# A recurrence evaluated four steps at a time: filler products in the transitions, an earlier first quad, a last quad inside the linear steps

## What was changed

Five things are done. The two small layers move from behind the evaluation and from the second linear pass to the starts of the second and third fine passes, on PE, ScalarE and GpSimd, each followed by four products whose result is not used; ten such products are put ahead of each linear pass. On PE the first quad of the evaluation waits for the path states of that quad alone. The differences of neighbouring path states, four subtractions on VectorE, become products with the identity and its negative on PE (`back`). VectorE's and ScalarE's work on the last quad, from `less_c` on, is done piece by piece in the first linear pass, and `off_start` goes behind the first product of the evaluation. ScalarE's copies into `k_a` are cut in halves.

```diff
+        def four_back(n):
+            return back_bank[n][:, :].rearrange("p (k q j) -> p k q j", k=KT, q=QUAD)
...
 # ScalarE, preparation, fine_pass, evaluate, linear_pass
             for g in range(GROUPS):
-                by_key(kept.k_a[64:P, g, :], key_rows[64:P, :])
-                yield
+                for half in (slice(0, HALF_T), slice(HALF_T, T)):
+                    by_key(kept.k_a[64:P, g, half], key_rows[64:P, half])
+                    yield
...
-                if beside is not None:
+                if number and s == 0:
+                    layer(number - 1, (c_sig, kept.gate)[number - 1])
+                elif beside is not None:
                     next(beside, None)
+                    if number == 1 and s == last:
+                        next(beside, None)
...
-            for n in range(QUADS + 2):
+            for n in range(QUADS + 1):
...
-                if n == QUADS:
-                    layer(0, c_sig)
...
-                if l < STEPS:
+                if number == 0 and l == QUAD:
+                    scale_up(QUADS - 1)
+                elif l < STEPS:
                     next(beside, None)
...
 # VectorE, evaluate
-                if n == 0:
-                    for m in range(QUADS):
-                        V.tensor_tensor(quad(rest, m), quad(path, m), path[:, :, QUAD * m + 1:QUAD * (m + 1) + 1, :], ALU.subtract).then_inc(back_set, 1)
...
+            for n in range(QUADS):
+                dve.wait_ge(r4_set, n + 1)
+                V.tensor_tensor(rh_at[n % 2][:, :, :, :], quad(r_at, n), quad(path, n), ALU.mult).then_inc(rh4_set, 1)
                 if n == 0:
+                    off_start()
+                else:
+                    least(n - 1)
+                dve.wait_ge(rh4_hi_set, n + 1)
+                V.tensor_tensor(rh_lo_at[n % 2][:, :, :, :], rh_at[n % 2][:, :, :, :], rh_hi_at[n % 2][:, :, :, :], ALU.subtract).then_inc(rh4_lo_set, 1)
                 if n:
+                    for _ in remainders(n - 1):
+                        pass
...
+        def remainders(m):
...
+            dve.wait_ge(back_sum, m + 1)
+            dve.wait_ge(u_less_set, m + 1)
+            V.tensor_tensor(quad(rest, m), four_back(m), u_less[:, :, :, :], ALU.add).then_inc(rest_set, 1)
+            yield
...
 # VectorE, linear_pass, at the end of each step
+                if number == 0 and l == 0:
+                    least(QUADS - 1)
+                    beside = remainders(QUADS - 1)
+                elif number == 0:
+                    next(beside, None)
...
 # PE, fine_pass
+                if s == 0:
+                    if number == 1:
+                        pe.wait_ge(cond_in, COND)
+                        pe.wait_ge(h0_in, 16)
+                        layer(0, c1T, h0T)
+                    else:
+                        pe.wait_ge(layer_h, 1)
+                        layer(1, c2T, c_h)
+                    keep_warm(4, layer_bank[2 - number])
                 new = (lambda k: fine_t[:, k, :]) if s else (lambda k: start16[:, k, :].rearrange("p (j a) -> p a j", a=HALVES))
                 pe.wait_ge(fine_t_set, FINE * number + s)
...
 # PE, evaluate
+        def back(n):
+
+            for k in range(KT):
+                for ident, first in ((kept.ident16, QUAD * n), (kept.ident_less, QUAD * n + 1)):
+                    mm = MM(four_back(n)[:, k, :, :], ident[:, :], path[:, k, first:first + QUAD, :], start=(k == 0 and ident is kept.ident16), stop=True, skip_group_check=True)
+            return mm
...
-            pe.wait_ge(path_set, 1 + FINE)
+            pe.wait_ge(path_set, QUAD)
             for n in range(QUADS + 1):
+                if n == 1:
+                    pe.wait_ge(path_set, 1 + FINE)
...
+                if n == QUADS:
+                    pe.wait_ge(u4_set, QUADS)
+                    back(QUADS - 1).then_inc(back_sum, 1)
+                elif n < QUADS - 1:
+                    back(n).then_inc(back_sum, 1)
...
 # PE, linear_pass
-            if number:
-                pe.wait_ge(layer_h, 1)
-                layer(1, c2T, c_h)
+
+            keep_warm(10, r_bank[1])
+            if number == 0:
+                pe.wait_ge(rest_set, QUADS - 1)
             pe.wait_ge(off_start_set, number + 1)
```

More of the change, by code:

```diff
@@ L89, in build @@
         kept.ident = sb("ident", [P, P])
-        kept.ident16 = sb("ident16", [P, P], F16)
+        kept.ident16, kept.ident_less = sb("ident16", [P, P], F16), sb("ident_less", [P, P], F16)
         kept.big_ident, kept.ident_by_key = sb("big_ident", [P, P], F16), sb("ident_by_key", [P, P], F16)
@@ L280, in gru_phase @@
         "r4_sum", "u4_sum", "c4_sum", "r4_set", "u4_set", "c4_set", "c_sq_set"))
-    rh4_set, rh4_hi_set, rh4_lo_set, less_set, back_set, u_less_set, rest_set, rest_up_set, by_set = (sem(name) for name in (
-        "rh4_set", "rh4_hi_set", "rh4_lo_set", "less_set", "back_set", "u_less_set", "rest_set", "rest_up_set", "by_set"))
+    rh4_set, rh4_hi_set, rh4_lo_set, less_set, back_sum, u_less_set, rest_set, rest_up_set, by_set = (sem(name) for name in (
+        "rh4_set", "rh4_hi_set", "rh4_lo_set", "less_set", "back_sum", "u_less_set", "rest_set", "rest_up_set", "by_set"))
     off_start_set, off_sum, off_r_sum, off_u_sum, off_c_sum = (sem(name) for name in (
@@ L341, in gru_phase @@
     off_bank = [cand_bank, side_bank]
-    layer_bank = [side_bank, u_bank[1]]
+    layer_bank, back_bank = [cand_bank, side_bank], [cand_bank, side_bank, cand_bank, u_bank[1]]
     def off_at(n):
@@ L482, in run_pool @@
             step(G.tensor_scalar(kept.select[:, s, :], kept.ident16[:, :], kept.stripe_is[:, s:s + 1], None, ALU.mult))
+        pool.wait_ge(layer_act, 1)
+        G.tensor_tensor(c_h[:, :], c_sum[:, :], c_sig[:, :], ALU.mult).then_inc(layer_h, 1)
         for j, (raw, hi, lo) in enumerate(early):
@@ L486, in run_pool @@
         pool.sem_inc(early_split, 1)
+        pool.wait_ge(layer_act, 2)
+        step(G.tensor_scalar(kept.gate[:, :], kept.gate[:, :], 1.0, None, ALU.add))
         def history():
@@ L497, in history_from_path @@
             pool.wait_ge(path_set, 1 + FINE)
-            pool.wait_ge(layer_act, 1)
-            G.tensor_tensor(c_h[:, :], c_sum[:, :], c_sig[:, :], ALU.mult).then_inc(layer_h, 1)
             pool.wait_ge(off_r_set, 1)
@@ L511, in sizes @@
             step(G.tensor_tensor(miss_sq[:, 1, :, :], off_sq[:, :, :], off_sq[:, :, :], ALU.mult))
-            pool.wait_ge(layer_act, 2)
-            step(G.tensor_scalar(kept.gate[:, :], kept.gate[:, :], 1.0, None, ALU.add))
             for q in range(STEPS - 1):
@@ L642, in fine_pass, with scale_up @@
                     act.sem_inc(counted_up, -fine_number(number, last))
+        def scale_up(m):
+            act.wait_ge(rest_set, m + 1)
+            first = QUAD * m + 1
+            A(rest_up[:, :, first:first + QUAD, :], quad(rest, m), ACT.Copy, scale=UP).then_inc(rest_up_set, 1)
         def evaluate():
-            for n in range(QUADS + 2):
+            for n in range(QUADS + 1):
                 if n < QUADS:
@@ L664, in evaluate @@
                 if n >= 2:
-                    act.wait_ge(rest_set, n - 1)
-                    first = QUAD * (n - 2) + 1
-                    A(rest_up[:, :, first:first + QUAD, :], quad(rest, n - 2), ACT.Copy, scale=UP).then_inc(rest_up_set, 1)
-                if n == QUADS:
-                    layer(0, c_sig)
+                    scale_up(n - 2)
         def linear_pass(number, beside):
@@ L695, in one_pass @@
                 act.sem_inc(counted_up, -STEPS)
+        act.wait_ge(ident_in, 32)
+        A(kept.ident_less[:, :], kept.ident16[:, :], ACT.Copy, scale=-1.0)
         work = preparation()
@@ L701, in run_act @@
         linear_pass(0, work)
-        layer(1, kept.gate)
         linear_pass(1, work)
@@ L874, in third_pass, with off_start @@
             dve.sem_inc(c_set, -fine_number(PASSES - 1, last))
+        def off_start():
+            V.tensor_tensor(t32[:, :, :], next_t[:, :, 0:FINE_CHUNKS:HALVES], path[:, :, 0, :], ALU.subtract).then_inc(moved, 1)
+            dve.wait_ge(path_set, 1 + FINE)
+            V.tensor_tensor(gap[:, :, 0:CHUNKS - 1], path[:, :, STEPS, 0:CHUNKS - 1], path[:, :, 0, 1:CHUNKS], ALU.subtract).then_inc(moved, 1)
+            dve.wait_ge(moved, moves + 1)
+            V.tensor_scalar(rest_up[:, :, 0, :], t32[:, :, :], UP, None, ALU.mult).then_inc(off_start_set, 1)
@@ new lines, in least @@
+        def least(m):
+            dve.wait_ge(c4_set, m + 1)
+            if m:
+                dve.wait_ge(by_set, 3 * m)
+                dve.wait_ge(rest_set, m)
+            V.tensor_tensor(less_c[:, :, :, :], quad(path, m), c_at[m % 2][:, :, :, :], ALU.subtract).then_inc(less_set, 1)
+        def remainders(m):
+            dve.wait_ge(less_set, m + 1)
+            dve.wait_ge(u4_set, m + 1)
+            V.scalar_tensor_tensor(out=u_less[:, :, :, :], in0=quad(u_at, m), scalar=1.0, in1=less_c[:, :, :, :], op0=ALU.subtract, op1=ALU.mult).then_inc(u_less_set, 1)
```

(47 more changed lines are left out.)

## The program it belongs to

```python
def step(h, xt):
    gi = jax.nn.sigmoid(jnp.concatenate([xt, h], axis=-1) @ W + W_b)
    r, u = gi[:, :units], gi[:, units:]
    c = jnp.tanh(jnp.concatenate([xt, r * h], axis=-1) @ U + U_b)
    h_new = u * h + (1.0 - u) * c
    return (h_new, h_new)
_, hs = lax.scan(step, h0, jnp.swapaxes(x, 0, 1))
...
x = x + attention(hs)                      # 16 heads, causal
...
h = jax.nn.silu(q_pool @ W1.T + b1)        # the two small layers, from the
gate = jax.nn.sigmoid(h @ W2.T + b2)       # vector of conditions alone
...
x = x + ffn(x + a)                         # a: the gated transform of x; 8 experts, 2 used
```

## Where the time went without the edit

| what | value |
|---|---|
| profiled execution, its own time | 312.43 us |
| its span on the slowest core | 310.5 us |
| PE busy | 245.8 us, 79% |
| VectorE (DVE) busy | 215.7 us, 69% |
| ScalarE (ACT) busy | 172.3 us, 55% |
| GpSimd (POOL) busy | 108.5 us, 35% |
| evaluation | about 103 to 129.7 us |
| linear passes | about 129.7 to 160, and 162 to 190 us |
| granted PE clock, 80 to 85 us | 0.52 |
| granted PE clock, 85 to 100 us | 1.00 |
| granted PE clock, 100 to 105 us | 0.68 |
| granted PE clock, 105 to 110 us | 0.63 |
| granted PE clock, 110 to 125 us | 1.00 |
| granted PE clock, 130 to 135 us | 0.50 |
| granted PE clock, 140 to 155 us | 1.00 |
| granted PE clock, 155 to 160 us | 0.64 |
| granted PE clock, 160 to 165 us | 0.50 |

### Profiler output for the unedited kernel

How to read it: one execution, slowest core, us unless ns; L and a number is a source line. 1 busy time by engine, 2 the same in 40 slices (tenths; PEclk the granted TensorE clock), 3 DMA queues, 4 the chain that set the end, 5 groups by cost and what they waited for, 6 DMA issues and landing times. The chain is left out here.

```text
span 310.5 us, 6839 instructions; the slowest of 8 cores (307.0 to 310.5 us)
## 1 busy us (share of the span) xinstructions
PE 245.8 (79%) x2651; PEld 174.4 (56%) x2651; DVE 215.7 (69%) x559; ACT 172.3 (55%) x407; POOL 108.5 (35%) x184
## 2 busy tenths in 40 slices
PE   0979687886887798498779986687977987978886
PEld 0734466764765587477667774354534543444675
DVE  3479456567888689867656775088699697866574
ACT  2736467466455367544672222163885686879431
POOL 3378300002000000282013552003475799687400
PEclk9999999799599599879957999595998798899999
DMA  6995000000000000000000000000000000000001
GB/s 121 314 282 152 1 3 2 0 3 2 0 3 0 2 1 2 0 3 2 2 2 0 2 5 3 4 2 0 0 1 2 0 1 2 0 0 3 0 2 36
DMA packets 7642, 7.47 MB, mean 24 GB/s; under 512 B 2358, under 2 KB 6134, under 8 KB 7606
## 3 DMA queue, kind: packets, MB, share of 16 engines
q1 hardware_dynamic: 6768, 6.20, 7.3%
q10 hardware_dynamic: 838, 0.79, 0.8%
HBM read 6.73 MB, written 0.26 MB: 23 GB/s over the span
## 5 line engine op out<-in xcount | busy, mean ns | idle before, releaser
L1478 POOL TENSOR_TENSOR probs_lo<-probs,probs_hi 128x512 f16<-128x512 f32 (+3 forms) x48 | 43.8, 922 | 43.5 <-ACT probs_hi L1538 43.0
L1605 DVE TENSOR_REDUCE peak<-att_bank 128x1 f32<-128x512 f32 (+3 forms) x48 | 25.6, 548 | 10.8 <-PE att_bank L1775 9.4
L1537 ACT ACTIVATE probs<-att_bank 128x512 f32<-128x512 f32 (+3 forms) x48 | 23.7, 494 | 14.0 <-PE att_bank L1802 9.5
L676 ACT ACTIVATE off<-gru_bank 128x128 f16<-128x128 f32 x32 | 8.8, 276 | 31.2 <-PE gru_bank L1237 31.2
L1538 ACT ACTIVATE probs_hi<-att_bank 128x512 f16<-128x512 f32 (+3 forms) x48 | 23.7, 493 | 0.0
L1772 PE MATMUL att_bank<-k_a,q_a 67*128 67x512 f16 (+3 forms) x48 | 17.2, 372 | 6.1 <-DVE peak L1605 5.3
L917 DVE SCALAR_TENSOR_TENSOR off_rh<-gru_bank,by_r 128x128 f16<-128x128 f32 x32 | 9.3, 291 | 16.6 <-PE gru_bank L1102 16.6
L1799 PE MATMUL att_bank<-q_a,k_a 97*128 97x512 f16 (+3 forms) x48 | 17.1, 356 | 2.6 <-ACT q_a L1510 1.9
L1632 DVE RECIPROCAL share<-prob_sums 128x128 f32<-128x128 f32 x16 | 14.7, 936 | 6.0 <-ACT prob_sums L1520 5.9
L1102 PE MATMUL gru_bank<-off,w_hi 128*128 128x64 f16 x128 | 9.9, 204 | 10.9 <-ACT off L676 8.2
L499 POOL TENSOR_TENSOR c_h<-c_sum,c_sig 128x2 f32<-128x2 f32 x1 | 0.7, 690 | 48.8 <-ACT c_sig L601 48.8
(11 more groups left out here) (337 smaller groups left out, 812.5 us busy)
## 6 DMA issues: line engine op xcount, KB each, us to landing
xT<-in_xT SPq DMA_DIRECT2D x2, 512.0 KB, 8.1
wo_raw<-in_woT SPq DMA_DIRECT2D x2, 512.0 KB, 8.9
w_raw<-in_W ACTq DMA_DIRECT2D x1, 512.0 KB, 10.0
w_raw<-in_W SPq DMA_DIRECT2D x1, 512.0 KB, 10.9
wq_raw<-in_wqT SPq DMA_DIRECT2D x1, 512.0 KB, 11.5
w_raw<-in_w1T SPq DMA_DIRECT2D x1, 512.0 KB, 7.5
w_raw<-in_w2T SPq DMA_DIRECT2D x1, 512.0 KB, 9.8
w_raw<-in_U ACTq DMA_DIRECT2D x1, 256.0 KB, 11.3
```

What stands on the lines that cost most here:

```text
L1478: G.tensor_tensor(tile_view(probs_lo[r], t), tile_view(probs[r], t), tile_view(probs_hi[r], t), ALU.subtract).then_inc(probs_split, 1)
L1537: A(tile_view(probs[r], t), tile, ACT.Exp, scale=SCORE_SCALE)
L1605: V.tensor_reduce(peak[:, c, g, qb:qb + 1], m_bank[turns.index(("max", i)) % 2][:, 0:max_width(i)], AX.X, ALU.max).then_inc(peak_done, 1)
```

## Forecast, written ahead of the run

Bound taken as a chain between engines: VectorE in the evaluation, the round trip PE, ScalarE, VectorE in the linear passes. Gains 4.4 + 2.8 + 1.4 + 2.3 + 1.0 + 0.3 = 12.2 us take 313.3 to 301.0 us, within 296.5 to 305.5.

## On the chip

The kernel now needs 3.4% less time.

The changed kernel takes 303.0 us (median of 4 runs, 302.21 to 311.85), the kernel before 312.64 us (median of 4, 311.39 to 314.28). The ratio is 0.9663, with a 95% interval of 0.9613 to 0.9714: 3.4% faster. The forecast was 301.0 us.

What follows compares the result with a forecast made beforehand.

Steps and rivals of the forecast that it cites:

- Earlier first quad: Start of the evaluation: PE keeps full clock and four subtractions leave VectorE, so the second product starts 4.4 us earlier.
- Middle rounds unchanged: Two middle rounds of the evaluation: stay bound by VectorE and keep their length.
- Last quad: End of the evaluation: VectorE's share moves into the linear steps, 3.3 us gone, 0.5 us given back inside five steps.
- clock in the first linear steps: Start of the first linear pass: with PE kept busy before it, three steps gain 0.47 us each, 1.4 us.
- Halved copies: Linear passes: k_a copies in halves of about 1.05 us fit behind off; three intervals gain 0.76 each, 2.3 us.
- Second linear pass: Its start: full clock and no small layer before it, ten filler products instead, about 1.0 us.
- Fine passes: The two transitions between fine passes: may keep part of their clock, 0.3 us.

## Looking back

### Why the prediction came out near, and which terms were off

The kernel went from 312.64 to 303.0 us, ratio 0.9663 (0.9613 to 0.9714). The forecast was 301.0 us, a gain of 12.2 us. The stretches from the second fine pass to the end of the linear passes, median of eight cores, shortened by 10.81 us, from 131.32 to 120.51 us. That the sum comes so near is in part luck. The early first quad with the middle rounds, and the last quad with the clock of the first linear steps, gave 2.7 us each, where 4.4 and 4.2 us were counted; the fine passes and the second linear pass gave 3.3 us, where 1.3 us were counted.

**The cause.** No one part makes the gain; four undone singly come to 10.0 us, beside the 10.8 us of all together. Starting the evaluation's first quad on PE behind the last fine products is worth 3.55 us: with PE made to wait for the whole path again, the last scan to the second `rh_at` took 7.30 instead of 4.00 us, and the two rounds behind it 10.91 instead of 10.66 us. VectorE's work on the last quad, moved into the linear steps, is worth 2.85 us: put back, it made the evaluation 3.29 us longer and the linear pass only 0.44 us shorter. Cutting ScalarE's copies into `k_a` in halves is worth 2.64 us. The filler products are worth 1.0 us by the medians and 0.6 us by the means over the cores. What is left, 0.8 us, is no measured term, since singly undone parts need not add up; the moved small layers and the differences on PE have not been run by themselves.

**Earlier first quad, 4.4 us forecast.** The forecast was that PE, idle until the whole path stands, begins the evaluation at half speed and keeps VectorE waiting. VectorE's wait ahead of the first `rh_at` fell from 2.01 to 0.41 us on the slowest cores. But the clock had fallen by then on only five of the eight cores, and the size was read on one, the slowest. From the last scan to the second `rh_at` that core took 8.23 us; the median of eight was 7.25 us, and the changed kernel has 4.00 us on each. The gain is 3.25 us. Three cores of the kernel before were at full clock all through this stretch; VectorE waited 0.76 us there for its first `rh_at`, and not at all for the second. Core 3:

```profile
102.38 0.74 DVE L754 TENSOR_TENSOR_SCAN next_t<-kept_t,ends_t 128x128 f32<-128x128 f32 x2
...
109.07 0.68 DVE L883 TENSOR_TENSOR rh_at<-r_at,path 128x512 f32<-128x512 f32 x1
```

That is 6.69 us. With the wait left in the changed kernel and 16 fillers put into it, so that the clock held, the stretch took 5.78 us. So at full clock the order of PE's products is worth 1.78 us, and 0.91 us goes with the work moved on VectorE: four subtractions, 2.49 us in all, are gone from between the two `rh_at`, and three shorter operations stand there. That second share is read from two kernels, not from a run of its own. The clock was worth 0.4 to 1.5 us more on the five cores where it had fallen. With the wait left in and not filled the stretch was 7.30 us, as PE, at half speed, set its length and not VectorE.

The Trainium skill, "TensorE: Matmul & The Clock Gate", Part 1, says that "the default state is throttled, and activity releases the throttle". The traces agree on seven of eight cores, where the clock fell with the wait of 1.95 us unfilled; on core 4 it was 1.00 while PE still idled, 0.74 and then 0.50 as it began. With the wait filled it was 1.00 throughout on all eight. On the eighth core it stayed at 1.00 through the unfilled wait too.

**Middle rounds unchanged, forecast.** They grew by 0.58 us (second to fourth `rh_at`, 10.08 to 10.66). `rest` now follows directly on `u_less`, which it needs. It starts 0.78 us behind it, where neighbouring operations start 0.60 to 0.61 us apart; before, `by_c` stood between. Two such waits of 0.18 us are 0.36 us. The rest stands ahead of the first `less_c`, which now waits for ScalarE:

```profile
110.50 0.69 DVE L902 TENSOR_TENSOR less_c<-path,c_at 128x512 f32<-128x512 f16 x1 [0.36 <-ACT c_at L666]
```

It starts 1.05 us behind the second `rh_at`, against 0.81 us on the full-clock cores before.

**Last quad, 3.3 us gone and 0.5 us given back; clock in the first linear steps, 1.4 us. This is the step that failed.** The prediction added a gain of clock and a small cost of extra work in the same steps, 0.9 us net. The first five steps took 9.48 us before and 9.66 us after, and the evaluation in front of them got shorter by 2.90 us: 2.7 us in place of 4.2. VectorE is the bound in these steps: it was busy 5.00 of 5 us. With the last quad inside, five steps took 9.58 to 9.71 us without the fillers too, on the cores whose clock had fallen as on those where it held. With the last quad outside and the clock held by fillers they took 8.74 us, so the moved work costs 0.92 us, nearly twice the 0.5 us counted. In the same steps at a fallen clock it was 9.54 us, so the clock is worth 0.80 us there. With the last quad inside it was worth nothing that the runs show, so the two terms exclude each other here.

**Halved copies, 2.3 us forecast.** The step was that a copy of 2.06 us makes a linear step of 2.37 us out of one of 1.61 us, and that a half fits beside it. Steps 13 to 15 of the first linear pass fell from 6.79 to 4.82 us and the last step, up to `miss`, from 2.07 to 1.49 us, 2.55 us together. With the copies whole in the changed kernel the median loss is 2.64 us: 2.15 us from the longer steps alone, on four cores that kept the clock, and 3.2 to 3.9 us on the four where it fell. Steps 6 to 12 between took 11.86 us, against 11.39 us before; that was not traced.

**Second linear pass, 1.0 us forecast,** for its start at full clock with ten fillers in place of a small layer. It was 1.6 us: 0.72 us up to its first `off_rh` and 0.89 us behind. The ten fillers did little for it: without them the pass began 0.25 us sooner on every core, its median length was the same, and the clock fell on one core of eight, which lost 0.76 us. With the fillers and whole copies ahead the clock fell on four. So the shorter steps ahead did more to hold the clock than the fillers.

**Fine passes, 0.3 us forecast,** as the two transitions between them were taken to keep only part of their clock. They gave 1.7 us, the term most undersized. Without the four fillers behind each small layer 1.25 us of it went away by the medians, and 0.8 us by the means over the cores.

### What to carry to other kernels

Before adding a gain of clock to a cost of extra work in the same steps, ask which engine bounds them afterwards: work moved into the slack of VectorE uses up the slack in which a faster PE would have shown. Fill a PE gap with work from further down if there is any: against leaving PE to wait it paid twice here (2.0 us of order, 1.5 us of clock). Fillers pay where PE comes right behind the gap on the chain and the clock would fall. Read a stretch on all cores before pricing it: the slowest core showed 8.23 us here where the median was 7.25 us and the cores at full clock had 6.69 us.

### What the runs showed of the hardware

Some of VectorE's operations on two SBUF tensors got longer while GpSimd worked. With the last quad moved, GpSimd begins its copies at 126.55 us; VectorE's timeline of the changed kernel, with the last operations of the quad:

```profile
129.63 0.49 DVE L949 TENSOR_TENSOR off_r<-off,r_at 128x128 f16<-128x128 f16 x1
130.04 0.28 DVE L950 TENSOR_TENSOR off_u<-off,u_at 128x128 f16<-128x128 f16 x1
130.24 0.28 DVE L952 SCALAR_TENSOR_TENSOR off_z<-gru_bank,by_u 128x128 f16<-128x128 f32 x1
...
130.71 0.68 DVE L912 TENSOR_TENSOR rest<-gru_bank,u_less 128x512 f32<-128x512 f32 x1
...
132.41 1.10 DVE L915 SCALAR_TENSOR_TENSOR by_c<-by_c,u_not_at 128x512 f16<-128x512 f16 x1
```

`by_c` takes 1.10 us here and 0.68 us in the evaluation, and `off_r` 0.49 instead of 0.28 us, while `off_z` and `rest`, with one operand in a PSUM bank, keep their lengths. All eight cores show the same. In the two linear passes none of the 144 `off_r` and `off_u` that GpSimd left alone took over 0.30 us; of the 368 that overlapped its work some took up to 0.70 us, and no `off_rh`, `off_z` or `off_c` over 0.30 us. The Trainium skill, "GPSIMD Engine Reference", section 1, Specifications, lists GpSimd's SBUF interfaces as shared with VectorE, with contention for instructions that have two SBUF inputs; the trace agrees. No run here moved GpSimd's copies away, so how much of the five steps it makes is open: with the last quad back in the evaluation and the clock held, they took 8.74 us, 0.7 us above five plain steps of 1.61 us.

The clock also fell behind two waits of 1.02 us each, without a longer gap. PE's timeline with the `k_a` copies whole, core 7:

```profile
150.06 0.29 PE L1126 MATMUL gru_bank<-off,w_hi 128*128 128x64 f16 x4 [1.02 <-ACT off L684]
...
152.44 0.39 PE L1126 MATMUL gru_bank<-off,w_hi 128*128 128x64 f16 x4 [1.02 <-ACT off L684]
```

After the second wait of 1.02 us four products take 0.39 instead of 0.29 us, half speed; the granted clock was 1.00 from 145 to 150 us, with PE busy 3.53 of 5 us, and 0.71 in the next 5 us. It fell so on four of the eight cores; the others ran the same copies at 1.00.
